# First weight chunk in three transfers, routing weights of three chunks put on the product, and a step order per engine

## The diff under test

The first chunk comes in three transfers (gate, up and down parts), each split by itself: high parts on ScalarE, low parts all on GpSimd. The router's weights move into the constants, whose first columns (identity and router) are transferred first. Tiles O0 and O1 change queues. For chunks 0 to 2 the gate is multiplied by U first ("up it"), and VectorE multiplies that product by the routing weights in a new step "weigh it"; GpSimd weights the gate from chunk 3 on. The logits are read straight from PSUM. Three more warm-up matmuls stand after the first turn. ORDER becomes four lists, one for each engine, in which steps stand differently than before.

```diff
+PE_ORDER = [
+    ("warm", 0), ("warm", 1), ("warm", 2), ("warm", 3), ("warm", 4), ("warm", 5), ("warm", 6), ("warm", 7), ("turn", "1", 0), ("warm", 8),
+    ("warm", 9), ("warm", 10), ("turn", "1", 1), ("turn", "1", 2), ("part", 0), ("logits",), ("part", 1), ("part", 2), ("U", 0), ("G", 1), ("U", 1),
+    ("spread",), ("G", 2), ("U", 2), ("G", 3), ("D", 0), ("U", 3), ("G", 4), ("U", 4), ("D", 1), ("U", 5), ("G", 5), ("D", 2), ("G", 6), ("D", 3),
...
+ACT_ORDER = [
+    ("first hi", 0), ("turn", "1", 0), ("whole", "1", 0), ("turn", "1", 1), ("turn", "1", 2), ("whole", "1", 1), ("whole", "1", 2), ("split hi", 1),
+    ("first hi", 1), ("first hi", 2), ("tanh", 0), ("tops",), ("split hi", 2), ("split hi", 3), ("tanh", 1), ("spread",), ("split hi", 4),
...
+DVE_ORDER = [
+    ("stats", "1", 0), ("stats", "1", 1), ("norm", "1", 0), ("stats", "1", 2), ("turn", "1", 0), ("norm", "1", 1), ("norm", "1", 2), ("turn", "1", 1),
+    ("turn", "1", 2), ("tops",), ("gate it", 0), ("route",), ("gate it", 1), ("up it", 0), ("weigh it", 0), ("split lo", 3), ("up it", 1),
+    ("weigh it", 1), ("gate it", 2), ("lo it", 0), ("up it", 2), ("weigh it", 2), ("split lo", 4), ("gate it", 3), ("lo it", 1), ("split lo", 5),
...
+POOL_ORDER = [
+    ("stats", "1", 0), ("stats", "1", 1), ("stats", "1", 2), ("first lo", 0), ("first lo", 1), ("pool lo", 1), ("first lo", 2), ("pool lo", 2),
+    ("gate it", 3), ("gate it", 4), ("gate it", 5), ("stats", "1", 3), ("gate it", 6), ("gate it", 7), ("gate it", 8), ("gate it", 9),
...
-            for t in FRONT[:2]:
+            for t in (FRONT[0], FRONT[2]):
                 sp.dma_start(X[:, t, :], x[t]).then_inc(x_in[t], 16)
-            for p in range(4):
+            for n, arrived in enumerate(first_in):
+                sp.dma_start(w_in[:, 0, third(n)], w_chunks[0][:, third(n)]).then_inc(arrived, 16)
+            for p in range(1, 4):
                 load(p)
...
-                    pe.wait_ge(*is_split(0))
+                    pe.wait_ge(first_lo, 1)
...
+                if name == "first hi":
+                    n, = at
+                    act.wait_ge(first_in[n], 16)
+                    copy(w_hi[:, 0, third(n)], w_in[:, 0, third(n)]).then_inc(first_hi, 1)
...
-                    wait(act, glu_done, m - 1)
+                    if m - 2 < EARLY:
+                        wait(act, mid_done, m - 1)
+                    else:
+                        act.wait_ge(glu_done, m - 1)
...
-            act.dma_start(X[:, FRONT[2], :], x[FRONT[2]]).then_inc(x_in[FRONT[2]], 16)
-            act.dma_start(const[:], consts).then_inc(const_in, 16)
-            act.dma_start(gate[:], w_gate).then_inc(gate_in, 16)
+            act.dma_start(X[:, FRONT[1], :], x[FRONT[1]]).then_inc(x_in[FRONT[1]], 16)
+            act.dma_start(const[:, K_ID:K_COS], consts[:, K_ID:K_COS]).then_inc(ident_in, 16)
+            act.dma_start(const[:, K_COS:K_ALL], consts[:, K_COS:K_ALL]).then_inc(const_in, 16)
...
-                    dve.wait_ge(weighted, m + 1)
-                    v.tensor_tensor(u, u, hid[:, m % 2, 0:FT], ALU.mult).then_inc(glu_done, 1)
+                    if m < EARLY:
+                        v.drain()
+                        v.tensor_tensor(u, u, hid[:, m % 2, 0:FT], ALU.mult).then_inc(mid_done, 1)
+                    else:
+                        dve.wait_ge(weighted, m + 1 - EARLY)
+                        v.tensor_tensor(u, u, hid[:, m % 2, 0:FT], ALU.mult).then_inc(glu_done, 1)
+                elif name == "weigh it":
+                    m, = at
+                    u = u_slots[m % U_SLOTS][:, 0:FT]
+                    dve.wait_ge(*is_taken(("spread",)))
+                    v.drain()
+                    v.tensor_tensor(u, u, spread, ALU.mult).then_inc(glu_done, 1)
...
+                elif name == "first lo":
+                    n, = at
+                    pool.wait_ge(first_hi, n + 1)
+                    cols = third(n)
+                    tt(w_lo[:, 0, cols], w_in[:, 0, cols], w_hi[:, 0, cols].bitcast(F32), ALU.subtract).then_inc(first_lo, 1)
```

More of the change, by code:

```diff
@@ L48 @@
 KEYS = {t: len(s) * P for t, s in SEEN.items()}
-K_COS = K_ID + P
+K_GATE = K_ID + P
+K_COS = K_GATE + CK * E
 K_SIN = K_COS + TILES * HALF
@@ L71 @@
 H_SLOTS = 3
[L74 to L77, removed]
[25 rows of a table removed]
[L103 to L107, removed]
[6 rows of a table removed]
[L114 to L121, removed]
-    ("hidden", 6), ("turn", "a", 3), ("h lo", 6), ("begin up", 7), ("qkv", 3), ("ksplit", 3), ("up", 7), ("begin gate", 8), ("gate", 8), ("gated", 8),
[13 rows of a table removed]
-    ("begin gate", 11), ("gather", 2, 1), ("back", 2, 1), ("gate", 11), ("turn", "y", 2), ("gated", 11), ("weigh", 11), ("proj", 2),
-    ("stats", "2", 2), ("hidden", 10), ("h lo", 10), ("begin up", 11), ("norm", "2", 2), ("up", 11), ("begin down", 9), ("turn", "2", 2),
-    ("whole", "2", 2), ("down", 9), ("begin gate", 12), ("logit", "2", 2), ("top", "2", 2), ("weights", "2", 2), ("gate", 12), ("gated", 12),
-    ("weigh", 12), ("hidden", 11), ("h lo", 11), ("begin up", 12), ("up", 12), ("begin down", 10), ("down", 10), ("begin gate", 13), ("gate", 13),
-    ("gated", 13), ("weigh", 13), ("hidden", 12), ("h lo", 12), ("begin up", 13), ("up", 13), ("begin down", 11), ("down", 11), ("add", 2, 1),
-    ("begin gate", 14), ("gate", 14), ("gated", 14), ("weigh", 14), ("hidden", 13), ("h lo", 13), ("begin up", 14), ("up", 14), ("begin down", 12),
-    ("down", 12), ("begin gate", 15), ("gate", 15), ("gated", 15), ("weigh", 15), ("hidden", 14), ("h lo", 14), ("begin up", 15), ("up", 15),
-    ("begin down", 13), ("down", 13), ("begin gate", 16), ("gate", 16), ("gated", 16), ("weigh", 16), ("hidden", 15), ("h lo", 15), ("begin up", 16),
-    ("up", 16), ("begin down", 14), ("down", 14), ("begin gate", 17), ("gate", 17), ("gated", 17), ("weigh", 17), ("hidden", 16), ("h lo", 16),
-    ("begin up", 17), ("up", 17), ("begin down", 15), ("down", 15), ("hidden", 17), ("begin down", 16), ("down", 16), ("h lo", 17),
-    ("begin down", 17), ("down", 17), ("add", 2, 2),
-]
@@ L149 @@
-assert all(ORDER.index(("add", 1, t)) < ORDER.index(("stats", "a", t)) for t in range(TILES))
-NTH = {}
-for _kind in {s[0] for s in ORDER}:
-    NTH.update({s: n + 1 for n, s in enumerate([s for s in ORDER if s[0] == _kind])})
+PE_ORDER = [
+    ("warm", 0), ("warm", 1), ("warm", 2), ("warm", 3), ("warm", 4), ("warm", 5), ("warm", 6), ("warm", 7), ("turn", "1", 0), ("warm", 8),
+    ("warm", 9), ("warm", 10), ("turn", "1", 1), ("turn", "1", 2), ("part", 0), ("logits",), ("part", 1), ("part", 2), ("U", 0), ("G", 1), ("U", 1),
[6 rows of a table added]
+    ("begin up", 1), ("gate", 1), ("up", 1), ("turn", "a", 0), ("turn", "a", 1), ("qkv", 0), ("qkv", 1), ("hidden", 0), ("kt", 0), ("begin gate", 2),
[5 rows of a table added]
+    ("down", 1), ("st", 1, 2, 0), ("st", 1, 2, 1), ("st", 1, 3, 0), ("begin gate", 4), ("begin down", 2), ("gate", 4), ("down", 2), ("av", 1, 2, 0),
+    ("st", 1, 3, 1), ("up", 4), ("av", 1, 2, 1), ("av", 1, 3, 0), ("begin gate", 5), ("av", 1, 3, 1), ("back", 1, 1), ("hidden", 4), ("gate", 5),
+    ("turn", "y", 1), ("begin up", 5), ("proj", 1), ("begin down", 3), ("up", 5), ("down", 3), ("begin down", 4), ("turn", "2", 1), ("hidden", 5),
+    ("qt", 2, 0, 0), ("logit", "2", 1), ("begin gate", 6), ("gate", 6), ("down", 4), ("begin down", 5), ("down", 5), ("begin gate", 7),
+    ("begin up", 6), ("gate", 7), ("qt", 2, 1, 0), ("turn", "a", 3), ("up", 6), ("qkv", 3), ("hidden", 6), ("begin up", 7), ("begin gate", 8),
[8 rows of a table added]
+    ("av", 2, 3, 2), ("back", 2, 0), ("av", 2, 3, 3), ("begin gate", 11), ("back", 2, 1), ("hidden", 10), ("turn", "y", 2), ("gate", 11), ("proj", 2),
+    ("begin up", 11), ("up", 11), ("begin down", 9), ("down", 9), ("turn", "2", 2), ("begin down", 10), ("hidden", 11), ("begin gate", 12),
+    ("gate", 12), ("begin up", 12), ("logit", "2", 2), ("down", 10), ("begin gate", 13), ("gate", 13), ("begin down", 11), ("up", 12), ("down", 11),
+    ("begin gate", 14), ("gate", 14), ("hidden", 12), ("begin up", 13), ("up", 13), ("begin gate", 15), ("begin down", 12), ("hidden", 13),
+    ("gate", 15), ("begin up", 14), ("down", 12), ("up", 14), ("begin down", 13), ("hidden", 14), ("begin up", 15), ("down", 13), ("begin gate", 16),
+    ("up", 15), ("gate", 16), ("begin down", 14), ("down", 14), ("hidden", 15), ("begin up", 16), ("begin gate", 17), ("up", 16), ("gate", 17),
+    ("begin up", 17), ("hidden", 16), ("begin down", 15), ("up", 17), ("down", 15), ("hidden", 17), ("begin down", 16), ("down", 16),
+    ("begin down", 17), ("down", 17),
+]
@@ new lines @@
+ACT_ORDER = [
+    ("first hi", 0), ("turn", "1", 0), ("whole", "1", 0), ("turn", "1", 1), ("turn", "1", 2), ("whole", "1", 1), ("whole", "1", 2), ("split hi", 1),
+    ("first hi", 1), ("first hi", 2), ("tanh", 0), ("tops",), ("split hi", 2), ("split hi", 3), ("tanh", 1), ("spread",), ("split hi", 4),
[8 rows of a table added]
```

(162 more changed lines are left out.)

1 line of the change is left out of this document (removed), and 100 rows, old and new, of tables (ACT_ORDER, DVE_ORDER, ORDER, PE_ORDER).

## The computation

```python
x = x + 0.5 * moe(layernorm(x))       # first mixture
x = x + attention(layernorm(x))       # 16 heads of 16, 4 kv heads, rope
x = x + 0.5 * moe(layernorm(x))       # second mixture, the same weights

def moe(x):
    probs = softmax(x @ gate_w.T)
    w = top 8 of probs, divided by their sum, spread over 32 experts
    g, u = x @ Wg[e].T, x @ Wu[e].T   # for every expert e
    return sum_e w[e] * ((silu(g) * u) @ Wd[e].T)
```

## Baseline

| what | value |
|---|---|
| time, median of 3 runs | 252.32 us |
| the profiled execution's own time | 251.36 us |
| its span, slowest core (core 3) | 249.6 us (cores 247.2 to 249.6) |
| TensorE (PE) busy | 224.5 us, 90% |
| VectorE (DVE) busy | 166.8 us, 67% |
| ScalarE (ACT) busy | 111.9 us, 45% |
| GpSimd (POOL) busy | 64.2 us, 26% |
| chain that ended last | PE 69%, DVE 15%, issue 5%, DMA 3%, POOL 3%, ACT 3% |

### Its profile

How to read it: one execution, slowest core, us unless ns; L and a number is a source line. 1 busy time by engine, 2 the same in 40 slices (tenths; PEclk the granted TensorE clock), 3 DMA queues, 4 the chain that set the end, 5 groups by cost and what they waited for, 6 DMA issues and landing times.

```text
span 249.6 us, 3708 instructions; the slowest of 8 cores (247.2 to 249.6 us)
## 1 busy us (share of the span) xinstructions
PE 224.5 (90%) x1283; PEld 190.6 (76%) x1283; DVE 166.8 (67%) x408; ACT 111.9 (45%) x229; POOL 64.2 (26%) x67
## 2 busy tenths in 40 slices
PE   5299799999999999597989899989799897999995
PEld 1299699999999999486657678856467566888884
DVE  2535877888995575778987765678995675553541
ACT  2417564445653434036488723240578932312210
POOL 7514424433333331322002202222101102032320
PEclk9999799999999999979999999999999997999999
DMA  6999980000000000000010010000000000000000
GB/s 152 277 294 344 332 284 22 1 3 0 3 0 0 3 0 1 0 3 0 0 42 5 0 42 3 1 0 0 1 3 0 0 0 0 4 0 24 0 0 21
DMA packets 5330, 11.64 MB, mean 47 GB/s; under 512 B 704, under 2 KB 1984, under 8 KB 5312
## 3 DMA queue, kind: packets, MB, share of 16 engines
q1 hardware_dynamic: 4880, 11.14, 14.2%
q10 hardware_dynamic: 432, 0.26, 0.6%
HBM read 11.14 MB, written 0.26 MB: 46 GB/s over the span
## 4 chain that ended last, share of the span: by engine, by line
PE 69%; DVE 15%; issue 5%; DMA 3%; POOL 3%; ACT 3%; DVEq 1%; POOLq 1%; SPq 0%; ACTq 0%
PE g_ps L410 4%; PE g_ps L412 4%; PE g_ps L411 4%; DMA w_in<-in_w 3%; PE acc L476 3%; PE acc L478 3%; PE acc L477 3%; DVE prob_lo L736 3%; PE acc L428 3%; PE g_ps L398 3%; PE acc L430 2%; PE acc L429 2%; PE g_ps L400 2%; PE u_ps L398 2%; PE u_ps L399 2%
## 5 line engine op out<-in xcount | busy, mean ns | idle before, releaser
L961 POOL TENSOR_TENSOR hid<-hid,R 128x512 f32<-128x512 f32 x18 | 24.2, 1344 | 104.5 <-DVE hid L767 97.8
L953 POOL TENSOR_TENSOR hid<-hid,spread 128x384 f32<-128x384 f32 x24 | 25.1, 1048 | 48.5 <-DVE hid L752 46.6
L752 DVE SCALAR_TENSOR_TENSOR hid<-hid,g_ps 128x384 f32<-128x384 f32 x24 | 13.2, 551 | 16.4 <-ACT hid L627 16.1
L410 PE MATMUL g_ps<-xt_hi,w_hi 128*128 128x384 f32 (+1 forms) x52 | 18.7, 359 | 4.6 <-DVE xt_lo L736 2.8
L613 ACT ACTIVATE w_hi<-w_in 128x768 fp32r<-128x768 f32 x24 | 19.7, 838 | 6.1 <-DMA w_in<-in_w 6.1
L736 DVE TENSOR_TENSOR w_lo<-w_in,w_hi 128x768 fp32r<-128x768 f32 (+1 forms) x22 | 21.4, 993 | 1.2 <-ACT w_hi L613 1.2
L736 DVE TENSOR_TENSOR prob_lo<-prob,prob_hi 128x512 fp32r<-128x512 f32 x24 | 18.6, 789 | 4.1 <-ACT prob L720 4.1
L428 PE MATMUL acc<-w_hi,h_hi 128*128 128x256 f32 x72 | 21.1, 294 | 0.0
L767 DVE SCALAR_TENSOR_TENSOR hid<-hid,g_ps 128x512 f32<-128x512 f32 x18 | 12.4, 686 | 12.6 <-ACT hid L640 12.6
L613 ACT ACTIVATE h_hi<-t_ps 128x512 fp32r<-128x512 f32 (+1 forms) x26 | 14.7, 566 | 13.4 <-PE t_ps L391 8.7
L640 ACT ACTIVATE hid<-g_ps 128x512 f32<-128x512 f32 x18 | 10.7, 597 | 22.1 <-PE g_ps L400 21.7
(11 more groups left out here) (192 smaller groups left out, 621.6 us busy)
## 6 DMA issues: line engine op xcount, KB each, us to landing
w_in<-in_w SPq DMA_DIRECT2D x24, 384.0 KB, 13.8
X<-in_x SPq DMA_DIRECT2D x3, 128.0 KB, 4.2
qkv_in<-in_qkv SPq DMA_DIRECT2D x1, 384.0 KB, 15.2
qkv_in<-in_proj SPq DMA_DIRECT2D x1, 256.0 KB, 3.2
mask<-in_mask SPq DMA_DIRECT2D x1, 256.0 KB, 2.9
out_y<-X SPq DMA_DIRECT2D x2, 128.0 KB, 1.9
X<-in_x ACTq DMA_DIRECT2D x1, 128.0 KB, 2.8
mask<-in_mask SPq DMA_DIRECT2D x1, 128.0 KB, 14.3
```

The lines of the kernel that those rows point to most:

```text
L410: nc.tensor.matmul(dst, hi, xt_hi[:, c, cols], start=(c == 0), stop=False)
L953: tt(h, h, spread, ALU.mult).then_inc(weighted, 1)
```

## Expected

The prediction took TensorE's waits for data and first results as the bound where the change acts first. Gains of 2.0 + 0.3 + 0.3 + 1.2 = 3.8 us off 252.32 gave 248.5 us, range 245.0 to 251.8.

## Measured

New time over old: 0.9918, so faster.

With the change the kernel takes 249.59 us (median of 5 runs, 249.43 to 250.07), the kernel before 251.61 us beside it; the ratio is 0.9918, with a 95% interval of 0.989 to 0.9947. That is 2.0 us less, where 3.8 us less than 252.32 had been forecast. The profiled execution took 249.97 us; its slowest core is core 5. In some executions of the kernels further down two or four cores were several per cent slower at a lower granted clock; these are left out of every median, which leaves three of six for the kernel with the middle of the front in the old order.

A forecast was written before the change was run, and what follows sets the result against it.

The forecast's parts named there:

- The start: Front: the first gate product, at 12.17 us after a 2.8 us TensorE wait, comes near 10.2 us; term 2.0 us.
- The wait before G 3: TensorE's 1.8 us stall: weighting the product removes 1.04 us of GpSimd but adds two VectorE passes; 0.3 us gain counted.
- The clock's term: Granted clock of 0.81 over the 9 us around the G 3 stall cost about 1.7 us; 0.3 us counted as regained.
- From 32 to 90 us TensorE is never idle ..., so what the front saves is passed on whole: Stretch from 32 to 90 us removes nothing and adds nothing, so the front's saving reaches the end whole.
- The rest: From 90 us on, separate orders per engine shorten waits such as 3.0 us for norm rows; 1.2 us gain, wide margin.
- The rival named in the prediction: Attention part: static orders add waits of 0.5 to 1 us and a lower-clock spell, giving 254 us; chance of slower 0.11.

## Looking back

### Why the prediction was right and where it was wrong

**The main cause.** The change gains 2.0 us (249.59 against 251.61) because its new orders of the attention and of the later mixtures gain over 2 us, while its earlier start is lost again in the first mixture. With those later steps alone put back in their old order the kernel took 251.7 us, a ratio of 0.9994 to the kernel before. With the middle of the first mixture (chunk 3 to its end) put back in its old order on all engines, and all else as in the change, it took 244.5 us (three executions), a ratio of 0.9726: the new order of that stretch costs 5.1 us.

Three legs are meant below, in means over the eight cores of a trace: from the start to G 3, the gate product of chunk 3 (G, U and D are TensorE's gate, up and down products of a chunk), from there to VectorE's first addition to X at the end of the first mixture, and from there to its last.

**The start: right.** The forecast was that the first gate product would move from 12.17 to about 10.2 us in core 3, 2.0 us earlier, since the copy of the second chunk no longer stands ahead of the first xt_hi on ScalarE. It moved to 9.6 us there, and over the eight cores from 11.4 to 9.2 us, 2.2 us earlier; G 3 moved from 27.3 to 24.7 us.

**The wait before G 3: right in size, too low in worth.** TensorE waited 1.8 us there for VectorE's gate of chunk 2. That wait was said to keep most of its size, because two added passes of VectorE replace GpSimd's 1.04 us, and 0.3 us was counted. It is 1.7 to 1.9 us. But with the gates of the first three chunks weighted on GpSimd again the new kernel took 250.4 us, 0.9 us more: the wait grew to 2.2 to 2.4 us, and the granted clock from 28 to 32 us fell to between 0.58 and 0.91 on seven of the eight cores (the upper level is 1.00, 2.4 GHz; the lower, 1.2 GHz, is 0.5). The terms of 0.3 us for the wait and 0.3 us for the clock stand against 0.9 us for the two together. The clock's term was sized too low: in the kernel before, the four cores at 0.57 to 0.71 there took 75.6 to 75.7 us for the leg behind G 3 and the other four 74.1 us; after, it is 1.00 on all eight, by these rows worth about 0.8 us in the mean.

**"From 32 to 90 us TensorE is never idle ..., so what the front saves is passed on whole": this step failed.** It read the idle time of the old order and took it for the new one, though the diff rewrites that stretch for every engine. After the change TensorE is idle 3.0 us from 32 to 98 us in core 5, and the leg from G 3 to the first addition to X took 78.1 us where it had taken 74.9 (mean of the cores). With the old order put back on all engines it took 73.6. On cores with a granted clock of 1.00 throughout, the leg takes 74.1 us before, 78.1 us after and 73.4 us with the old order put back, so the new order costs 4.7 us in it. One of the new holes, in the timeline after, core 5 (start us, us, engine, operation, and what ended the idle time before it):

```profile
31.88 0.54 DVE L793 SCALAR_TENSOR_TENSOR hid<-hid,g_ps 128x384 f32<-128x384 f32 x1
...
32.34 2.65 DVE L779 TENSOR_TENSOR w_lo<-w_in,w_hi 128x768 fp32r<-128x768 f32 x2
...
32.56 1.62 POOL L1003 TENSOR_TENSOR hid<-hid,spread 128x384 f32<-128x384 f32 x1 [1.89 <-DVE hid L793]
...
34.91 0.55 DVE L803 TENSOR_TENSOR u_ps<-u_ps,hid 128x384 f32<-128x384 f32 x1
...
35.56 0.49 ACT L670 ACTIVATE hid<-g_ps 128x384 f32<-128x384 f32 x1 [1.11 <-DVE u_ps L803]
...
35.85 0.94 DVE L779 TENSOR_TENSOR w_lo<-w_in,w_hi 128x768 fp32r<-128x768 f32 x1
...
36.71 0.54 DVE L793 SCALAR_TENSOR_TENSOR hid<-hid,g_ps 128x384 f32<-128x384 f32 x1
...
37.40 0.41 PE L446 MATMUL g_ps<-xt_hi,w_hi 128*128 128x384 f32 x1 [1.15 <-DVE hid L793]
```

VectorE makes gate 4 at 31.88 us, then two splits of weights, and only then "up it" 3 at 34.91 us. Tanh 5 must wait for that, since it writes over the gate that "up it" 3 reads, and starts at 35.56. Then VectorE is in a further split, gate 5 comes at 36.71, and G 6 at 37.40. TensorE meanwhile has only D 2 to do, as its new order stands ("G", 5), ("D", 2), ("G", 6); the old one had U 5 and D 2 there. The two orders go short at the same place, one by being late and one by having nothing to fill in.

**Which engine's order.** Not VectorE's or TensorE's alone. With VectorE's and ScalarE's old order there the kernel took 249.5 us, with TensorE's and ScalarE's 250.3 us, with all four 244.5 us. That neither of the two halves is enough is shown. That it takes just TensorE's and VectorE's is not, since ScalarE's order and the place of one small GpSimd step were old too in the fast kernel. Why one old order is not enough was only read from the traces: with VectorE's old order TensorE's waits for a gate fall from 2.9 to 1.0 us, but it now waits 1.2 us for the low part of a hidden product; with its own old order it still waits 3.2 us for gates that VectorE makes late, and 0.9 us for such a low part (core 5, from 32 to 98 us).

**The collisions of VectorE and GpSimd: a cost, not the cause.** A weight split on VectorE takes 0.95 us alone and up to 1.78 us beside GpSimd's weighting. Moving ten weight splits to later places in VectorE's order took half of these collisions away and VectorE's splits from 24.8 to 21.8 us in all, and left the kernel at 250.0 us.

**The rest: right in its sign, less than half in size.** 1.2 us was counted from 90 us on. The leg from the first to the last addition fell from 143.6 to 140.3 us, by 3.3 us, and 2.1 us of time came back when it was undone. TensorE's listed waits from 100 us on fell from 12.6 to 11.4 us in core 5, the one for the norm's rows by 1.1 us.

Part of the 3.3 us is the granted clock, for which nothing was counted here. Before, it falls to the lower level on all eight cores at about 105 us, right behind a wait of 2.5 us for the norm's rows, and on six once more at about 207 us, behind waits of 0.7 and 1.0 us. After, it does so at about 110 us on two cores, behind a wait that is now 1.7 us, and nowhere near 207 us, where one wait of 1.0 us is left. The leg takes 140.1 us on the six cores without such a stretch, 140.9 and 141.0 us on the two with one; before, 142.8 us on the one core with a single stretch of usual length, 143.6 to 143.9 us on the others. So a stretch costs about 0.9 us, and an estimate by these rows gives the clock 1.4 us of the 3.3 us in the mean and the shorter waits 1.9 us. No run was made to part the two.

**The rival named in the prediction**, by which the time would rise, put new waits in the attention part, by steps that TensorE reaches before VectorE has served them, and gave 254 us. Such waits did arise, but in the first mixture, and were smaller than what the start and the rest gave; behind the first mixture the waits became shorter.

The sum was 2.0 + 0.3 + 0.3 + 1.2 = 3.8 us. In the mean of the cores it was 2.6 for the start up to G 3, 3.3 for the rest and a loss of 3.2 between them, 2.7 us; in the time of the slowest core 2.0 us came through. That the time fell in the range is in part luck: the middle was put at nothing and lost 3.2 us, the rest was put at 1.2 and gave 3.3 us, and these two misses partly cancel.

### What to carry to other kernels

A stretch without idle time in the trace before says nothing about the same stretch once its order is rewritten. Then ask of each pair of orders what TensorE has left to do between two steps that wait on each other, and what VectorE does in that time. A change that reorders several stretches is best tried stretch by stretch: here one stretch cost 5.1 us of a change that seemed to gain 2.0. And when orders of several engines were made together, putting back one of them can show nothing (249.5 and 250.3 us) where putting back all shows the whole (244.5 us). Compare a leg on cores whose granted clock was the same: there it repeated within 0.2 us here, while the mean over all cores hid 0.8 us of a loss of 4.0.
